# Value gathers within the search, logit gathers by chunk, and neighbour sums ahead of the weights

### What does this kernel compute?

```python
# x: 4096 x 128, adj: 4096 x 4096, about three entries to a row, diagonal set
h = layernorm(x)
node_support = (adj without diagonal) @ h
edge_output = gru(node_support, h, edge weights)
# for each of three heads:
hW = h @ W
hp, hm = (adj_ > 0) @ hW, (adj_ < 0) @ hW
e_plus  = leaky_relu(concat(hp, hm) @ a)
e_minus = leaky_relu(concat(hm, hp) @ a)
att = softmax(where(adj_ > 0, e_plus, where(adj_ < 0, e_minus, -9e15)), axis=1)
edge_support += (att * adj_ @ hW) / 3
node_output = gru(edge_support, h, node weights)
x = x + diag(adj) * edge_output + diag(adj) * node_output
# then a 30-step feed-forward, a polynomial graph layer and a mixture of experts
```

### Which lines change?

In the search, the sign of the diagonal is taken after the first tile's sign pass, and no longer ahead of it; the centred weights, the table's rows and logits and the products behind them are issued in another order. The 36 early value gathers follow quads 1 to 4, nine each, and no longer quads 1 to 6, six each. In the attention, the third chunk of a quad of `eg` is gathered first and counts on a semaphore of its own; value gathers come after the third quad and from the fifth on; the last neighbour sums stand ahead of the wait for weights.

```diff
@@ search, ScalarE
             put_turned(0)
             put_turned(1)
-            act.wait_ge(d_in, 16)
-            nc.scalar.activation(diag_sign[:, :], k.dcol[:, :], ACT.Sign).then_inc(diag_signed, 1)
             for i in range(EARLY):
                 sign(i)
                 if i < EARLY - 1:
                     put_turned(2 * i + 2)
                     put_turned(2 * i + 3)
+                if i == 0:
+                    act.wait_ge(d_in, 16)
+                    nc.scalar.activation(diag_sign[:, :], k.dcol[:, :], ACT.Sign).then_inc(diag_signed, 1)
@@ search, VectorE (wa_centred is made after the first half's statistics, too)
             for g in range(4):
                 normal_rows(g)
+                if g >= 2:
+                    put_logits(g - 2)
             dve_.wait_ge(diag_signed, 1)
...
             for i in range(EARLY):
-                put_logits(2 * i)
-                put_logits(2 * i + 1)
-                if i < 2:
-                    normal_rows(2 * i + 4)
-                    normal_rows(2 * i + 5)
+                if i < EARLY - 1:
+                    if i < 2:
+                        normal_rows(2 * i + 4)
+                        normal_rows(2 * i + 5)
+                    put_logits(2 * i + 2)
+                    put_logits(2 * i + 3)
                 pick(i)
@@ search, TensorE
             pe.wait_ge(wa_centred, 1)
+            logits(0)
+            logits(1)
+            turn_rows(2)
+            turn_rows(3)
             for i in range(EARLY):
-                logits(2 * i)
-                logits(2 * i + 1)
                 if i < EARLY - 1:
-                    turn_rows(2 * i + 2)
-                    turn_rows(2 * i + 3)
+                    logits(2 * i + 2)
+                    logits(2 * i + 3)
+                if i < EARLY - 2:
+                    turn_rows(2 * i + 4)
+                    turn_rows(2 * i + 5)
                 fold(i)
@@ search, GpSimd (VALUE_QUADS = 4, EARLY_VALUES = 36)
-                    value_gathers(k, d, pool, range((q - 1) * EARLY_VALUES // (QUADS - 2),
-                                                    min(q, QUADS - 2) * EARLY_VALUES // (QUADS - 2)))
+                    value_gathers(k, d, pool, range(min(q - 1, VALUE_QUADS) * EARLY_VALUES // VALUE_QUADS,
+                                                    min(q, VALUE_QUADS) * EARLY_VALUES // VALUE_QUADS))
@@ attention, GpSimd (FIRST_VALUE = 44)
-            for q in range(QUADS):
+            def fetch(q):
+                ts = range(q * QUAD, (q + 1) * QUAD)
                 if q >= 2:
-                    pool.wait_ge(gathered[q % 2], QUAD_GATHERS * (q // 2))
-                for t in range(q * QUAD, (q + 1) * QUAD):
-                    for n in range(CHUNKS):
+                    pool.wait_ge(edge_gathered[q % 2], 16 * QUAD * (q // 2))
+                    pool.wait_ge(gathered[q % 2], 32 * QUAD * (q // 2))
+                for t in ts:
+                    gather(nc, eg[:, t, 2, :], k.e_all, k.idx[:, t, 2:3]).then_inc(edge_gathered[q % 2], 16)
+                for t in ts:
+                    for n in range(2):
                         gather(nc, eg[:, t, n, :], k.e_all, k.idx[:, t, n:n + 1]).then_inc(gathered[q % 2], 16)
-                value_gathers(k, d, pool, range(min(FIRST_VALUE + q * VALUES, TILES * CHUNKS),
-                                                min(FIRST_VALUE + (q + 1) * VALUES, TILES * CHUNKS)))
+
+            values = [FIRST_VALUE] + [QUAD * CHUNKS * (v + 1) for v in range(3, QUADS)]
+            fetch(0)
+            fetch(1)
+            fetch(2)
+            value_gathers(k, d, pool, range(values[0], values[1]))
+            fetch(3)
+            for q in range(4, QUADS):
+                fetch(q)
+                value_gathers(k, d, pool, range(values[q - 3], values[q - 2]))
@@ attention, VectorE: to_rows, then shift
-                dve_.wait_ge(gathered[q % 2], QUAD_GATHERS * (q // 2 + 1))
+                dve_.wait_ge(edge_gathered[q % 2], 16 * QUAD * (q // 2 + 1))
                 nc.vector.tensor_tensor(e_spill[:, :, :, :], over_heads(k.mask[:, quad_of(q), :], SPILL),
...
             def shift(q):
                 ts = quad_of(q)
+                dve_.wait_ge(gathered[q % 2], 32 * QUAD * (q // 2 + 1))
                 dve_.wait_ge(rowed, q + 1)
@@ attention, TensorE
-            pe.wait_ge(w_in, 16 * WEIGHTS)
             neighbour_sums(k, pe, QUADS - 1)
             dense.tensor(pe)
+            pe.wait_ge(w_in, 16 * WEIGHTS)
```

More of the change, by code:

```diff
@@ L47 @@
 GAP_VALUES = 8
+VALUE_QUADS = 4
 CHUNKS = 3
@@ L496, in _ @@
                     nc.vector.tensor_copy(wa[:, :], bank_a[:, 0:2 * HEADS]).then_inc(wa_put, 1)
-            dve_.wait_ge(wa_averaged, 1)
-            nc.vector.scalar_tensor_tensor(wa_c[:, :], bank_a[:, 8:8 + 2 * HEADS], -1.0 / C, wa[:, :],
-                                           ALU.mult, ALU.add).then_inc(wa_centred, 1)
+                    dve_.wait_ge(wa_averaged, 1)
+                    nc.vector.scalar_tensor_tensor(wa_c[:, :], bank_a[:, 8:8 + 2 * HEADS], -1.0 / C, wa[:, :],
+                                                   ALU.mult, ALU.add).then_inc(wa_centred, 1)
             def normal_rows(g):
@@ L1070, in attend @@
         gathered = [k.sem(f"e_gathered{i}") for i in range(2)]
+        edge_gathered = [k.sem(f"e_edge_gathered{i}") for i in range(2)]
         PAIRS = TILES // 2
-        FIRST_VALUE, VALUES = EARLY_VALUES + GAP_VALUES, 12
+        FIRST_VALUE = EARLY_VALUES + GAP_VALUES
         WEIGHTS = 12
```

### What did one profiled run look like?

The page is one execution under the profiler, slowest core; times in us unless marked ns, Lnnn a source line. Parts: engine busy times, 40 slices in busy tenths (PEclk is TensorE's granted clock), DMA queues, the critical chain, the costliest instruction groups (busy, mean ns, idle before and its releaser), DMA issues. The chain is left out here.

```text
span 1426.0 us, 24582 instructions
## 1 busy us (share of the span) xinstructions
PE 1148.0 (81%) x5825; PEld 736.9 (52%) x5836; DVE 1061.7 (74%) x4652; ACT 787.4 (55%) x1519; POOL 903.5 (63%) x967
## 2 busy tenths in 40 slices
PE   4766863138899995199999999999959998199998
PEld 3323422124445553177777777777734444155555
DVE  6557664225666774899999999999958887488996
ACT  3656660003334432399999999999923333044443
POOL 3247777477777300499999999999932222766550
PEclk9867565558989998599999999999979999599999
DMA  8999981200000000000000000000000000211110
GB/s 297 406 357 375 402 321 41 62 2 5 9 12 9 12 8 22 2 2 0 0 0 0 0 0 0 0 0 0 0 31 16 15 15 1 82 49 49 42 49 15
DMA packets 37334, 96.49 MB, mean 68 GB/s; under 512 B 20706, under 2 KB 26895, under 8 KB 32786
## 3 DMA queue, kind: packets, MB, share of 16 engines
q1 hardware_dynamic: 14862, 80.45, 14.3%
q0 software_dynamic: 12288, 13.10, 4.4%
q10 hardware_dynamic: 10116, 2.16, 0.8%
HBM read 89.14 MB, written 6.54 MB: 67 GB/s over the span
## 5 line engine op out<-in xcount | busy, mean ns | idle before, releaser
L1758 PE MATMUL ffn_bank_z<-ffn_wc,ffn_turned 128*128 128x128 f32 x1920 | 278.9, 288 | 0.0
L1758 PEld LDWEIGHTS ffn_bank_z<-ffn_wc,ffn_turned 128*128 128x128 f32 x1920 | 233.1, 191 | 54.6 <-issue 54.6
L1724 POOL TENSOR_TENSOR ffn_rstd<-ffn_moments,minus_half 128x4 f32<-128x4 f32 x240 | 241.9, 1008 | 23.1 <-DVE ffn_moments L1706 18.4
L1697 DVE BATCH_NORM_STATS2 ffn_stats<-ffn_silu 128x6 f32<-128x128 f32 x960 | 199.6, 271 | 1.1 <-ACT ffn_silu L1663 1.1
L1731 POOL TENSOR_TENSOR ffn_scaled<-ffn_silu,ffn_rstd 128x384 f32<-128x384 f32 x240 | 198.9, 829 | 0.0
L1685 DVE SCALAR_TENSOR_TENSOR ffn_blend<-ffn_tanh,ffn_bank_z 128x512 f32<-128x512 f32 x232 | 159.6, 688 | 23.3 <-ACT ffn_tanh L1657 6.2
L1747 PE MATMUL ffn_bank_t<-ident,ffn_scaled 128*128 128x128 f32 x960 | 145.5, 275 | 25.7 <-POOL ffn_scaled L1731 25.7
L759 POOL DMA_INDIRECT g<-t_rows,idx x96 | 97.3, 1014 | 87.2 <-DMA t_rows<-row_to_edge 41.8
L1663 ACT ACTIVATE ffn_silu<-ffn_blend 128x512 f32<-128x512 f32 x240 | 151.2, 630 | 0.0
L1668 ACT ACTIVATE ffn_turned<-ffn_bank_t 128x512 f32<-128x512 f32 x240 | 143.4, 598 | 7.9 <-PE ffn_bank_t L1747 7.1
L316 ACT ACTIVATE signs<-adj_rows 128x4096 bf16<-128x4096 f32 x32 | 115.3, 3617 | 52.8 <-DMA adj_rows<-in_adj 52.8
(11 more groups left out here) (333 smaller groups left out, 1907.5 us busy)
## 6 DMA issues: line engine op xcount, KB each, us to landing
adj_rows<-in_adj SPq DMA_DIRECT2D x32, 2048.0 KB, 13.5
x<-in_x SPq DMA_DIRECT2D x2, 1024.0 KB, 6.6
own_h<-t_rows SPq DMA_DIRECT2D x16, 128.0 KB, 2.2
y_rows<-y SPq DMA_DIRECT2D x4, 512.0 KB, 2.6
out<-x SPq DMA_DIRECT2D x8, 256.0 KB, 2.0
g<-t_rows,idx POOLq DMA_INDIRECT x96, 7.0
val<-in_adj,value_idx POOLq DMA_INDIRECT x96, 2.7
eg<-e_rows,idx POOLq DMA_INDIRECT x96
```

What stands on the lines that cost most here:

```text
L1697: ins = nc.vector.bn_stats(stats[j % 2][:, q, 0:6], act_out[j % QUADS][:, q, :])
L1724: nc.gpsimd.tensor_tensor(rstd[j % 4][:, :], moments[j % 4][:, :, 1], k.minus_half[:, 0:QUAD], ALU.pow).then_inc(s_rstd, 1)
L1758: mm = nc.tensor.matmul(out, turned_sb[j % 2][:, q * C:(q + 1) * C], k.ffn_wc[:, :], start=False, stop=(q == QUAD - 1))
```

### How fast was the old version?

| what | value |
|---|---|
| median of three runs | 1427.57 us |
| the profiled execution, its own time | 1427.76 us |
| its span in the profile | 1426.0 us |
| PE busy | 1148.0 us (81%) |
| DVE busy | 1061.7 us (74%) |
| ACT busy | 787.4 us (55%) |
| POOL busy | 903.5 us (63%) |
| value gathers, 96 | 98.3 us busy, 1024 ns each |
| gathers of `g`, 96 | 97.3 us busy, 1014 ns each |
| gathers of `eg`, 96 | 102.3 us busy, 1065 ns each |

### Did it help?

The edit saved 3.2% of the run time.

The changed kernel takes 1381.37 us, the median of four runs (1379.20 to 1383.08), against 1427.24 us for the kernel before (four runs, 1425.71 to 1428.98). The ratio is 0.9677, 95% interval 0.966 to 0.9695: 45.9 us faster. The profiled execution took 1383.08 us, with a span of 1381.4 us, 44.6 us under the span before.

A forecast was written before the change was run, and what follows sets the result against it. Four stretches were taken to bound the kernel: search front, wait for weights, first quad's row product, gather-set pace of the next quads. 6.5 + 8.4 + 2.4 + 31.5 = 48.8 us, so 1427.6 becomes 1379 us, between 1369 and 1391.

The forecast's parts named there:

- The third chunk first: First quad of logits: row product hidden behind the other eight gathers, so the shift loses 2.4 us.
- The wait for weights: Last neighbour sums, which do not read the weights: without the wait, logits' gathers follow the eighth value gather, 8.4 us sooner.
- the adjacency stream moves up by about 5 us: Search: with the first sign pass ahead of the diagonal's wait, the loads behind it move up by about 5 us.
- front term: Search: earlier adjacency stream plus earlier value gathers filling GpSimd's 1.67 us wait for an edge index, together 6.5 us.
- the pace: Attention's next four quads: 36.0 us of VectorE waits for gathers, less an allowance of 4 to 5 us: 31.5 us.
- behind the last shift: Stages behind the attention's quads: claimed not to change.
- The rival that would have made the kernel slower: Search: earlier value gathers hold back its gathers, nine more on the path, no lead kept: 1439 us; slower given 0.02.

### Why was the prediction right, and where it was not?

The forecast was 1379 us, within 1369 to 1391; measured were 1381.37 us, 45.9 us under the kernel before.

**Main cause.** GpSimd issues one gather every 1.3 us, and the value gathers stood in the way of the gathers of logits. With twelve values behind each quad's twelve logits a quad came every 31.3 us, and VectorE stood 20.27, 5.25, 4.64 and 5.87 us waiting for it, though the computation takes 27.5 us a quad where nothing waits for gathers. Moving the attention's value gathers behind the third quad, and nothing else, took the kernel from 1428.8 to 1398.16 us (ratio 0.9786, 0.9748 to 0.9824): 31 of the 46 us. The wait of 20.27 us shrank to 4.59 by it, and the three behind it went. A quad's shift is VectorE's first operation that needs all of its twelve gathers; the stretch from the first quad's shift to the last fell from 217.3 to 184.8 us by this move alone, and to 184.0 in the whole change. The prediction counted those waits, took 4 to 5 us off and had 31.5 us; the two traces differ by 33.3 in this stretch: right in mechanism and size.

**The third chunk first.** Fetching the shared edges' logits ahead of a quad's other eight gathers was to hide the row product, VectorE's and TensorE's work on them, for 2.4 us at the first quad; the first shift moved 1.8 us against the gathers' start. Alone this order is worth more, 5.7 us (ratio 0.996, 0.9931 to 0.9989): its trace gains 4.0 us at the quad where the gathers stop setting the pace and 2.2 at the third. With the values moved there is little of that left.

**The wait for weights.** The last neighbour sums stood behind weights that they do not read, and the first gather of logits was to come 8.4 us sooner. It came 8.3 us sooner, counted from the first value gather of the attention, and the move alone measured 9.0 us (ratio 0.9937, 0.9907 to 0.9966).

**The step that failed: the adjacency stream moves up by about 5 us.** The prediction took the diagonal's landing at 26.2 us as given and had the loads run through once the first sign pass no longer waited for it. The pass did start at 14.92 instead of 26.36 us, and one more load was issued at 21.28 instead of 29.99 us. But the diagonal then landed only at 32.0 us, with the second pass waiting for it, and the next load left at 35.75 us against 35.83 before. The pause of the DMA engines moved from 25-30 to 30-35 us. With the diagonal's sign put off by one more tile it moved on to 35-45 us, the transfer having taken 37.6 us instead of 31.1. So the 16 KB of the diagonal land just after the loads beside them have drained, and each load let in ahead of the wait delays what is waited for. The sixth sign pass, the first that waits for the stream again, came 2.0 us sooner in the two traces (51.87 against 53.83 us), and the first gather from the table, which the stream was to bring forward too, 0.5 us (61.72 against 62.21).

The Trainium skill (DMA: Bandwidth & Descriptors, Queues, rings and completion order) says that an engine takes turns between its queues packet by packet; by that rule a transfer of thousands of tiny pieces gets one turn for each large packet of its neighbour. The trace agrees: the two transfers are on different queues, and in the kernel before the diagonal's moved 143 packets beside the neighbour's 143 from 10 to 15 us, 145 beside 144 from 15 to 20 us, and 1836 of its 4112 from 24 to 26 us, when the neighbour moved 4.

**The size of the front term.** Forecast were 6.5 us for the whole search: 5 from the stream, the rest from a wait of 1.67 us for indices that earlier value gathers would fill. The profiled pair shows 3.9 us at the last gather and 2.9 us in the attention. The changed search alone measured 7.6 us (ratio 0.9947, 0.9921 to 0.9973), and the means of the traces give 4.8 us in the attention. So the sum was near, and its parts were wrong; that they came close together is luck. In four traces of the old search the waits for indices behind the second quad come to 1.67, 8.64, 7.19 and 1.01 us, and the kernel before happened to be profiled with a small one; with nine early values a quad there is none. With the early values put back to six a quad they are 7.93 us, and the last gather was issued at 252.23 us, against 246.99 in the changed kernel and 252.85 in the mean of the four. By the means, the values gave some 4 us and the reordered front 1.7; in the profiled pair alone the front gave more, 2.7 of the 3.9. The time of the run with the values put back, 1383.10 us (ratio 0.9686, 0.9644 to 0.9729), is too wide to confirm either, so this split is read from traces and not settled.

**The sum.** Against the 48.8 us forecast, the profiled pair has 44.6: the search gave 2.9 instead of 6.5, with 1.0 us of that loss in a longer pause between search and attention, the first quad 1.8 instead of 2.4, the pace 33.3 instead of 31.5, and behind the last shift the pair loses 1.7 us that were forecast as nothing. This last loss need not be the change's: from the last shift to the end of the span the eight profiled executions take between 912.7 and 915.2 us, and the lowest of them has the same attention as the highest. In part the total came out near because the errors have both signs. The four parts measured alone add up to some 53 us, more than the 45.9 together, but their intervals, some four to five us to each side, leave open how much of that is overlap.

The rival that would have made the kernel slower, value gathers holding back the search by nine on the path, did not come: the last gather of the search stands at 246.99, 247.07 and, with the diagonal later, 249.01 us in the three traces with nine values behind a quad, and at 249.90 us or later in the five with six.

### What carries over to other kernels?

Where one engine issues all gathers at a fixed price, count the price times the gathers that stand ahead of each consumer, stage by stage, and move those that are needed later out of the first ones' way: the same gathers in another order were worth 31 us here. A wait placed once for everything that follows also holds what does not need it; here that cost 9 us. And a small transfer made of tiny pieces is only as early as the bulk transfers beside it allow: letting more of those in moves its landing too, so keep the next bulk load from depending on it. To issue it first is not enough: here it was issued at 0.83 us and the first adjacency load at 2.96. Holding those loads back until it has landed, or fetching it in larger pieces, was not tried.

### What did the runs show of the hardware?

While one engine waited for gathers, TensorE's granted clock fell as well. In the kernel before the stretch from 300 to 350 us has a mean granted clock of 0.76 of the full 2.4 GHz and TensorE busy for 33.24 us, with pauses while the gathers were late:

```profile
300.00:350.00 50.00, 33.24 (x112) 17.85 (x112) 21.07 (x53) 12.31 (x24) 38.73 (x38) 0.76 0.05 4
```

In the changed kernel the same stretch is without pauses and at full clock, and so are those behind it:

```profile
260.00:300.00 40.00, 17.30 (x55) 10.56 (x56) 13.73 (x36) 3.67 (x7) 30.87 (x31) 0.58 0.21 35
300.00:350.00 50.00, 49.76 (x193) 26.77 (x192) 39.01 (x99) 21.35 (x43) 39.07 (x36) 1.00 0.09 10
```

How much of the gain is the clock was not separated from the waits; TensorE's busy time over the whole span, 1148.0 us before and 1145.3 after, speaks for a small part. From 300 to 500 us TensorE is some 49.8 of every 50 us busy and VectorE waits for no gather any more, so TensorE and no longer GpSimd seems to set the time of the attention. Further work on its gathers has the 5.01 us left that VectorE waits at the first quad; that was not tried.

The gathers' issue has a nearly steady price on GpSimd: 1.00 us busy for most of them, and 0.30 us of idle time ahead of the next. The means of the three kinds are 1015, 1042 and 1070 ns in the changed kernel.

The pause of GpSimd between the two stages was 4.99 or 5.00 us in the five traces with six early values a quad, and 5.97 us in the three with nine. What makes that 1.0 us was not found.

The adjacency stream is not steady: in four traces with the same code, its last pass started anywhere between 209.75 and 218.64 us, more than the whole front of this change is worth. One pair of profiles cannot price a change of a few microseconds there.
